# Mixture-of-experts tail in half-size units of plain float32, with token scatters interleaved between output scatters

**Profile.** How to read it: one execution, slowest core, us unless ns; L and a number is a source line. 1 busy time by engine, 2 the same in 40 slices (tenths; PEclk the granted TensorE clock), 3 DMA queues, 4 the chain that set the end, 5 groups by cost and what they waited for, 6 DMA issues and landing times.

```text
span 536.6 us, 7675 instructions
## 1 busy us (share of the span) xinstructions
PE 398.7 (74%) x1726; PEld 281.5 (52%) x1726; DVE 291.5 (54%) x1161; ACT 298.0 (56%) x627; POOL 318.4 (59%) x352
## 2 busy tenths in 40 slices
PE   1547675646479999999999698999999999990000
PEld 1437564645357666666666464666666666640000
DVE  4376768667756778757766722233233323321795
ACT  3579766656566867866774333344444444430563
POOL 5021258566575047757777777777777755565464
PEclk9976757676758999999999889899999999996555
DMA  7645431625291434635554638766666666412997
GB/s 214 207 139 156 101 131 50 207 79 144 87 306 57 144 105 139 201 116 168 174 191 150 211 129 254 243 200 190 195 194 196 206 198 196 138 39 62 316 361 241
DMA packets 73757, 91.66 MB, mean 171 GB/s; under 512 B 8457, under 2 KB 53169, under 8 KB 73713
## 3 DMA queue, kind: packets, MB, share of 16 engines
q1 hardware_dynamic: 64624, 72.42, 43.5%
q0 software_dynamic: 9088, 18.76, 10.2%
HBM read 60.02 MB, written 31.13 MB: 170 GB/s over the span
## 4 chain that ended last, share of the span: by engine, by line
PE 55%; DVE 14%; ACT 10%; issue 7%; DMA 6%; POOL 4%; SPq 2%; ACTq 0%; POOLq 0%; DVEq 0%
PE bank L1095 22%; PE bank L1084 6%; PE bank L1086 6%; PE bank L1087 6%; PE bank L1068 3%; DVE x_all L953 3%; ACT xn L479 3%; DMA y_buf<-y_dram 3%; POOL rows_dram L425 3%; PE bank L1105 3%; ACT att L523 2%; PE bank L1003 2%; PE bank L1013 1%; PE bank L980 1%; DMA xg<-rows_dram 1%
## 5 line engine op out<-in xcount | busy, mean ns | idle before, releaser
L397 POOL DMA_INDIRECT y_dram<-y_sb,dest x156 | 151.7, 973 | 61.1 <-issue 45.4
L425 POOL DMA_INDIRECT rows_dram<-pay,row_i x128 | 125.8, 982 | 82.1 <-DVE pay L662 45.2
L1095 PE MATMUL bank<-act_h,w_now 128*128 128x512 f32 x312 | 157.5, 605 | 6.9 <-DVE yT L899 6.9
L556 ACT ACTIVATE act_h<-bank,b_cols 128x512 f32<-128x512 f32 x156 | 106.3, 686 | 89.8 <-PE bank L1087 88.9
L1084 PE MATMUL bank<-xT_hi,w_now 128*128 128x512 f32 x156 | 82.3, 528 | 7.7 <-issue 6.9
L1095 PEld LDWEIGHTS bank<-act_h,w_now 128*128 128x128 f32 x312 | 58.7, 193 | 35.5 <-issue 16.7
L881 DVE TENSOR_TENSOR xT_lo<-bank,xT_hi 128x512 fp32r<-128x512 f32 x39 | 26.9, 689 | 75.7 <-ACT xT_hi L546 75.6
L1086 PE MATMUL bank<-xT_lo,w_now 128*128 128x512 f32 x156 | 63.6, 408 | 0.3 <-DVE xT_lo L881 0.3
L1087 PE MATMUL bank<-xT_hi,w_now 128*128 128x512 f32 x156 | 63.4, 407 | 0.0
L899 DVE TENSOR_SCALAR yT<-bank,b_cols 128x512 f32<-128x512 f32 x39 | 29.3, 751 | 49.3 <-PE bank L1095 45.9
L546 ACT ACTIVATE xT_hi<-bank 128x512 fp32r<-128x512 f32 x39 | 23.3, 598 | 40.5 <-PE bank L1068 40.5
(11 more groups left out here) (148 smaller groups left out, 673.1 us busy)
## 6 DMA issues: line engine op xcount, KB each, us to landing
w_now<-w_dram SPq DMA_DIRECT2D x39, 512.0 KB, 5.0
xg<-rows_dram SPq DMA_DIRECT2D x39, 260.0 KB, 3.2
w_now<-in_L_ffn_W_dram SPq DMA_DIRECT2D x39, 256.0 KB, 3.0
y_buf<-y_dram SPq DMA_DIRECT2D x16, 512.0 KB, 5.4
x_all<-in_x_dram SPq DMA_DIRECT2D x16, 256.0 KB, 4.4
adj_ring<-in_adj_dram SPq DMA_DIRECT2D x16, 256.0 KB, 4.4
w_dram<-y_sb SPq DMA_DIRECT2D x8, 512.0 KB, 3.9
out_dram<-x_all SPq DMA_DIRECT2D x16, 256.0 KB, 5.6
```

The lines of the kernel that those rows point to most:

```text
L397: pool.indirect_dma_start(y_dram, bass.IndirectOffsetOnAxis(ap=dest[:, q % DESTS, t:t + 1], axis=0), y_sb[:, q % YS, t, :], None).then_inc ...
L425: pool.indirect_dma_start(rows_dram, bass.IndirectOffsetOnAxis(ap=row_i[:, k, j * G + g:j * G + g + 1], axis=0), pay[:, j % SLOTS, g, :], ...
L556: act.activation(act_h[:, i % 2, c], bank[5 + c % 2][:], ACT.Gelu, bias=column(b1_cols, which_expert, c)).then_inc(gelu_done, 1)
L1095: pe.matmul(bank[7][:], w2_now[:, q % WS, c * P:(c + 1) * P], act_h[:, q % 2, c], start=c == 0, stop=c == C - 1).then_inc(out_done, 1)
```

**Timings so far.**

| | us |
|---|---|
| median of 3 runs | 535.31 |
| lowest, highest | 534.74, 538.9 |
| profiled execution | 538.38 |
| its span on the core | 536.6 |
| PE busy in the span | 398.7 (74%) |
| POOL busy in the span | 318.4 (59%) |
| ACT busy, DVE busy | 298.0 (56%), 291.5 (54%) |

**Computes.**

```python
def _L0_gnn_ref(input, adj, W, a):
    h = input @ W
    s = jnp.einsum('bnf,f->bn', h, a[:F_out, 0] + a[F_out:, 0])
    e = jax.nn.leaky_relu(s, 0.2)[:, :, None]
    att = jax.nn.softmax(jnp.where(adj > 0, e, NEG), axis=2)
    return jax.nn.elu(jnp.einsum('bij,bjf->bif', att, h))

def _L0_ffn_ref(x, Wg, bg, W1, b1, W2, b2):      # D=128, H=512, E=8
    xf = x.reshape(-1, D)
    top_w, top_i = jax.lax.top_k(xf @ Wg + bg, 2)
    top_w = jax.nn.softmax(top_w, axis=-1)
    w_dense = jnp.sum(jax.nn.one_hot(top_i, E) * top_w[..., None], axis=1)
    out = jnp.zeros_like(xf)
    for e in range(E):
        h = jax.nn.gelu(xf @ W1[e] + b1[e], approximate=False)
        out = out + w_dense[:, e:e + 1] * (h @ W2[e] + b2[e])
    return out.reshape(B, L, D)

x = x + _L0_gnn_ref(_layernorm(x), adj, W, a)
x = x + _L0_ffn_ref(_layernorm(x), Wg, bg, W1, b1, W2, b2)
```

**Patch.** The first 25 units remain quads, and are now all planned as full ones. The rest is 21 halves of 256 rows instead of 14 quads. A half loads W1 as it is and computes the first layer as one plain float32 product; its second layer, turns, copies and scatters have half the columns or tiles. The padding is written before the last quad, and only the halves wait for it. In the steps with quads the scatters of a batch's rows no longer go out for two batches at a time: each step has two y scatters of a quad each, and half the rows of a batch behind each (two batches in step 20, the last batch after the steps).

```diff
-    NQ = K * T // QUAD + E - 1
+    HALF = QUAD // 2
...
-    EARLY = [6, 8, 10, 12, 14]
-    PHASES = [(b, 0 if k == 0 else sure(EARLY[k - 1]), sure(b)) for k, b in enumerate(EARLY)] + [(NB, sure(EARLY[-1]), NQ)]
+    EARLY = [6, 8, 10, 12, 14, NB]
+    FULL = sure(NB)
+    NQ = FULL + (K * T - FULL * QUAD) // HALF + E - 1
+    PHASES = [(b, 0 if k == 0 else sure(EARLY[k - 1]), sure(b)) for k, b in enumerate(EARLY)] + [(NB, FULL, NQ)]
+
+    def tiles(unit):
+        return TILES if unit < FULL else TILES // 2
+
+    def rows_of(unit):
+        return tiles(unit) * P
...
@@ SyncE
-                    if batches == NB:
+                    if i == FULL:
                         sp.wait_ge(pads_out, 16 * E)
                         sp.wait_ge(spare_out, 16)
...
-                sp.dma_start(w1_now[:, i % WS].rearrange("p k h -> p (k h)").bitcast(F32),
-                             w_dram[bass.ds(whose, 1)].rearrange("o p k h -> (o p) (k h)")).then_inc(w1_here[i % WS], 16)
+                if i < FULL:
+                    sp.dma_start(w1_now[:, i % WS].rearrange("p k h -> p (k h)").bitcast(F32),
+                                 w_dram[bass.ds(whose, 1)].rearrange("o p k h -> (o p) (k h)")).then_inc(w1_here[i % WS], 16)
+                else:
+                    sp.dma_start(w1_half[:, i % WS],
+                                 W1[bass.ds(whose, 1)].rearrange("o p h -> (o p) h")).then_inc(w1_here[i % WS], 16)
...
@@ GpSimd
             def scatter_out(q):
                 pool.wait_ge(dest_made, q + 1)
                 pool.wait_ge(y_copied, q + 1)
-                for t in range(TILES):
+                for t in range(tiles(q)):
...
+            def due(t):
+                return [j for j in range(ZONE - 5, NB) if j + (7 if j < NB - 2 else 6) == t]
...
                 n = group_ending(t - 5)
-                if n is not None:
+                if n is not None and t < ZONE:
                     start, end = GROUPS[n]
...
-                        for g in range(G):
-                            for k in range(K):
-                                pool.indirect_dma_start(
-                                    rows_dram, bass.IndirectOffsetOnAxis(ap=row_i[:, k, j * G + g:j * G + g + 1], axis=0),
-                                    pay[:, j % SLOTS, g, :], None).then_inc(sent[j % SLOTS], 16)
-
-                while iterations(t) and n is None and out_next <= iterations(t)[0] - 2:
-                    scatter_out(out_next)
-                    out_next += 1
-            for q in range(out_next, NQ):
+                        scatter_rows(j, range(G))
+                if t >= ZONE:
+
+                    for half in range(2):
+                        if iterations(t)[half] >= 3:
+                            scatter_out(iterations(t)[half] - 3)
+                        for j in due(t):
+                            pool.wait_ge(placed, next(n for n, (_, end) in enumerate(GROUPS) if j < end) + 1)
+                            pool.wait_ge(normed2, j + 1)
+                            pool.wait_ge(token_set, j + 1)
+                            scatter_rows(j, range(half * G // 2, (half + 1) * G // 2))
+            for q in range(AFTER - 3, NQ):
                 scatter_out(q)
+                for j in due(STEPS) if q == AFTER - 3 else []:
+                    pool.wait_ge(placed, len(GROUPS))
+                    pool.wait_ge(normed2, NB)
+                    pool.wait_ge(token_set, NB)
+                    scatter_rows(j, range(G))
...
@@ VectorE
             def turned_low(q):
+                if q >= FULL:
+                    return
...
             plan_after(len(GROUPS) - 1)
+            plan(len(PHASES) - 1)
...
@@ TensorE
+                if q >= FULL:
+                    pe.matmul(bank[5 + c % 2][:, 0:HALF], w1_half[:, q % WS, hidden], xT[:, q % 2], start=True, stop=True).then_inc(pre_done, 1)
+                    return
                 pe.matmul(bank[5 + c % 2][:], w_high_c, xT_hi[:, q % 2], start=True, stop=False)
                 pe.wait_ge(gT_low, q + 1)
                 pe.matmul(bank[5 + c % 2][:], w_high_c, xT_lo[:, q % 2], start=False, stop=False)
                 pe.matmul(bank[5 + c % 2][:], w_low_c, xT_hi[:, q % 2], start=False, stop=True).then_inc(pre_done, 1)
...
-                pe.matmul(bank[7][:], w2_now[:, q % WS, c * P:(c + 1) * P], act_h[:, q % 2, c], start=c == 0, stop=c == C - 1).then_inc(out_done, 1)
+                pe.matmul(bank[7][:, 0:rows_of(q)], w2_now[:, q % WS, c * P:(c + 1) * P], act_h[:, q % 2, c, 0:rows_of(q)],
+                          start=c == 0, stop=c == C - 1).then_inc(out_done, 1)
```

More of the change, by code:

```diff
@@ L110, in gat_moe @@
         xT_lo = sb("xT_lo", [P, 2, QUAD], F32R)
+        xT = sb("xT", [P, 2, HALF])
+        w1_half = sb("w1_half", [P, WS, H])
         stats = sb("stats", [P, G, 6])
@@ L146, in gat_moe @@
         row_i = sb("row_i", [P, K, B], I32)
-        base_i = sb("base_i", [P, E], I32)
-        base = sb("base", [P, E])
+        base_i = sb("base_i", [P, E + 1], I32)
+        base = sb("base", [P, E + 1])
         token_i = sb("token_i", [P, B], I32)
@@ L158, in gat_moe @@
         y_in = y_buf[:, 0:AHEAD * G * K * D].rearrange("p (a g k d) -> p a g k d", a=AHEAD, g=G, k=K)
-        NR = -(-NQ // 4) * 4
+        NR = max(end - start for _, start, end in PHASES)
         quad_i = sb("quad_i", [P, NR], I32)
         quad = sb("quad", [P, NR])
-        quads = sb("quads", [P, 6, E])
+        quads = sb("quads", [P, 5, E])
         total = sb("total", [P, E])
-        taken = sb("taken", [P, E + 1])
+        at = sb("at", [P, E + 1])
+        ends = sb("ends", [P, E])
         quads_i = sb("quads_i", [P, 2, E], I32)
         past = sb("past", [P, 2, E, NR])
-        expert = sb("expert", [P, NR])
-        expert_i = sb("expert_i", [P, NR], I32)
+        expert = sb("expert", [P, NQ])
+        expert_i = sb("expert_i", [P, NQ], I32)
         start_f = sb("start_f", [P, NR])
-        start_i = sb("start_i", [P, NR], I32)
+        start_i = sb("start_i", [P, NQ], I32)
         pad_row = sb("pad_row", [P, E], I32)
@@ L254, in u_bank, with landed @@
             return 6 if j % 2 and j + 2 < ZONE else 1
+        def landed(q):
+            return 16 * sum(tiles(k) for k in range(q % YS, q + 1, YS)) if q >= 0 else 0
         def phase_of(quad):
@@ L316, in _ @@
                     for e in range(E):
-                        at = sp.snap(pad_at[e], min_val=0, max_val=E * REGION - QUAD)
-                        sp.dma_start(rows_dram[bass.ds(at, QUAD), :].rearrange("(p t) c -> p (t c)", t=TILES),
+                        at_row = sp.snap(pad_at[e], min_val=0, max_val=E * REGION - QUAD)
+                        sp.dma_start(rows_dram[bass.ds(at_row, QUAD), :].rearrange("(p t) c -> p (t c)", t=TILES),
                                      pad[:, e].rearrange("p t c -> p (t c)")).then_inc(pads_out, 16)
@@ L333, in _ @@
                 wait(sp, dest_made, i - LOADS + 1)
-                at = sp.snap(start_at[register_of(i)], min_val=0, max_val=E * REGION + (SPARE - 1) * QUAD)
-                sp.dma_start(xg[:, s].rearrange("p t c -> p (t c)"),
-                             rows_dram[bass.ds(at, QUAD), :].rearrange("(p t) c -> p (t c)", t=TILES)).then_inc(xg_in[s], 16)
+                at_row = sp.snap(start_at[register_of(i)], min_val=0, max_val=E * REGION + (SPARE - 1) * QUAD)
+                sp.dma_start(xg[:, s, 0:tiles(i)].rearrange("p t c -> p (t c)"),
+                             rows_dram[bass.ds(at_row, rows_of(i)), :].rearrange("(p t) c -> p (t c)", t=tiles(i))).then_inc(xg_in[s], 16)
                 whose = sp.snap(of_expert[register_of(i)], min_val=0, max_val=E - 1)
                 wait(sp, pre_done, (i - WS + 1) * C)
-                sp.dma_start(w1_now[:, i % WS].rearrange("p k h -> p (k h)").bitcast(F32),
-                             w_dram[bass.ds(whose, 1)].rearrange("o p k h -> (o p) (k h)")).then_inc(w1_here[i % WS], 16)
+                if i < FULL:
[4 more added lines that the diff above has]
+                                 W1[bass.ds(whose, 1)].rearrange("o p h -> (o p) h")).then_inc(w1_here[i % WS], 16)
                 wait(sp, out_done, (i - WS + 1) * C)
@@ L345, in _ @@
             for s in range(YS):
-                sp.wait_ge(scattered[s], 16 * TILES * len(range(s, NQ, YS)))
+                sp.wait_ge(scattered[s], landed(max(q for q in range(NQ) if q % YS == s)))
             def fetch(j):
@@ L368, in _ @@
             pool.memset(ones[:], 1.0)
-            pool.memset(taken[:], 0.0)
             pool.memset(reset[:], 1.0)
@@ L372, in _ @@
             pool.iota(rev_i[:], pattern=[[-1, E]], base=E, channel_multiplier=0)
-            pool.iota(base_i[:], pattern=[[REGION, E]], base=0, channel_multiplier=0)
+            pool.iota(base_i[:], pattern=[[REGION, E + 1]], base=0, channel_multiplier=0)
             pool.iota(token_i[:], pattern=[[K * G * N, NB], [K, G]], base=0, channel_multiplier=K * G)
@@ L381, in _ @@
             pool.memset(reset[:, :, 0:1], 0.0)
```

(63 more changed lines are left out.)

**Effect.** New time over old: 1.0096, so slower.

The changed kernel takes 542.15 us (median of 8 runs, 540.65 to 544.54), the kernel before in the same runs 536.51 us: a ratio of 1.0096, with a 95% interval of 1.0065 to 1.0128. It is 1% slower, where 532 us, a little faster, was predicted; 542.15 us lies inside the predicted range, and the direction is what was wrong. The traced execution took 541.58 us with a span of 539.8 us, 3.2 us above the span before.

A forecast was written before the change was run, and what follows sets the result against it. GpSimd's scatters were taken to set the pace first, TensorE from about 336 us at 7.11 us a quad. The terms -17 - 5 + 15 + 3 + 2 gave -2 to -3 us: 532 us, range 516 to 545.

The forecast's parts named there:

- The rows go out late and hold up the gathers: In steps with quads, 16 scatters take 20.4 us against TensorE's 17 to 18; quad 21 begins near 359: +15 us.
- The padding ahead of quad 24, +3 us: Before quad 24: the eight pad writes now stand there and cost +3 us.
- The halves, -17 us and +2 for their loads: TensorE's end: 21 halves take 82 us where 14 quads took 99.5, -17 us; register loads and gathers, +2 us.
- Fewer scatters behind the last copy, -5 us: At the very end: half as many scatters follow the last copy, 4 of 1.27 us less, -5 us.
- The strongest way to slower: In the tail: SyncE's three transfers per half stretch it from 3.9 to 4.7 us, giving the 17 us back: 549 us.

**Why the prediction was wrong, though most of its terms were right.**

The main cause of the outcome is the new order of GpSimd's scatters. Put into the kernel with quads alone, it takes the time from 537.77 to 562.85 us (+25.1). The halves alone, with the old order, take it to 521.63 us (-16.1). Together they measure +5.6 us, not the +9.0 that the two add up to: in the kernel with halves the order costs 20.5 us. Of these, 14.0 us go when only the rows of each step are put ahead of its y scatters (528.15 us instead of 542.15); the other 6.5 us are a longer wait at the end of the program. The prediction, 532 us or 3 us faster, had the halves and the late rows with the right signs, and nothing for the end.

- **The rows go out late and hold up the gathers: right.** The forecast was that the rows for quad 17 would be out near 324 us, that quad 17 would be turned near 330 and quad 21 near 359. The trace shows 320.4, 328.59 and 358.72. Two quads' y scatters of four each and the eight of a batch's rows make 16 scatters of 1.27 us in a step, 20.4 us, where TensorE took about 17 us for two quads before. GpSimd falls further behind from step to step: quad 9 is turned 0.1 us later than before, quad 13 6.3 us and quad 17 18.9 us. What TensorE waits for is queued behind what nobody waits for. The forecast's +15 us came out as +13.4, because it had put quad 21 of the kernel before at 343.6 us; the trace has 345.30, a beat lengthened by a lower clock behind the wait for quad 20.
- **The padding ahead of quad 24, +3 us: right, and a little more.** Quad 24 is 3.3 us late, and 1.6 us more go at a lower clock behind it. With the padding spread over four quads the kernel took 536.45 us. By quad 24's turn the forecast had +18 us; the traces have 366.64 before and 383.34 after, +16.7.
- **The halves, -17 us and +2 for their loads: the beat was right, the sum too good.** A half takes 3.98 us against the 3.9 forecast, and 21 of them 16.0 us less than 14 quads. From quad 24's turn to the last copy into the y buffers, though, 114.5 us became 103.8, only 10.8 us less, where the forecast had 15. Of the 5.2 us between 16.0 and 10.8, 1.6 are the lower clock behind quad 24's wait and 2.9 are three waits of 0.9 to 1.0 us for VectorE's bias copy, two where quads and halves meet and one among the halves; the rest is not traced to a line. The +2 us for loads and gathers did not show: no half waited for its gather.
- **Fewer scatters behind the last copy, -5 us: right in kind, too small.** The forecast counted four scatters fewer; three instead of eight start behind the last copy. From there to the first load of y rows it was 13.1 us (481.16 to 494.29) and is 5.9 us (487.10 to 492.96): -7.3.
- **A term that was not in the sum: GpSimd's drain at the end of the program, +5.1 us.** This is the step that failed: the sum stopped where the last y rows were scattered, as if all behind it took as long as before. The drain went from 4665 to 9725 ns, and SyncE's wait at the last barrier from 1.0 to 6.1 us. Without it the traces add up to +16.7 - 10.8 - 7.3 - 0.5 = -1.9 us (0.5 us is the shorter stretch from the first y load to the drain); with it to +3.2, as the spans differ. The medians differ by 2.4 us more, since the execution traced before was one of the slower ones of its kernel, and the one traced after a little faster than its median.
- **That -1.9 us stands next to the forecast's -2 to -3 us is in part luck.** The halves gave 4.2 us less than forecast; the late rows cost 1.6 us less and the last scatters gave 2.3 us more, and these nearly cancel.
- **The strongest way to slower, a half stretched to 4.7 us by SyncE's transfers: it did not happen.** The halves run at 3.98 us without a wait for a gather.

What makes the drain longer is shown only as far as the order, with one traced execution of each kernel. The three kernels with the old order have 2.5 to 4.7 us: in quads, in halves, and in halves with more waits. All five kernels in which every step has its own rows and y scatters have 9.7 to 10.5 us, rows first or not. Neither the number of scatters (284 with 4.7 and with 10.5 us, 270 with 2.5 and with 9.7), nor the waits in GpSimd's program, nor the length of its idle stretch accounts for it. What GpSimd does in that time stays open.

**What to carry to other kernels.**

When an engine that works in order is behind, sort its queue by who waits: rows that gate a gather go ahead of results that only free a buffer, even if both are late. Measure the two halves of a change apart before you sum them; here -16 us were hidden under +20 to +25. And look at the last instruction of every engine up to the final barrier: a term that sits behind the last output can turn the sign of a small sum.

**What the runs showed of the hardware.**

- GpSimd's drain at the end of the program took 2.5, 2.5 and 4.7 us with one order of its scatters and 9.7, 9.7, 10.1, 10.1 and 10.5 us with the other. SyncE's wait at the last barrier was 0.2 us with the drains of 2.5 us, 1.0 us with that of 4.7, and 6.1 to 6.9 us with the long ones.
- A scatter of 128 rows occupied GpSimd for 0.97 us, the next followed 0.30 us later, and the data of the last row of batch 13 landed 2.46 us after its scatter began. The Trainium skill, "Perfetto Trace Analysis", section "DMA Instruction — SWDGE (GPSIMD)", says that the end the profiler gives for such an instruction is that of writing the descriptors and not of moving the data; the trace agrees, with 0.97 against 2.46 us.
- A delay of 3.3 us in one gather cost a further 1.6 us: behind it the granted clock was 0.68 from 383.34 to 388.0 us, between its two levels of 1.2 and 2.4 GHz, after 1.00 from 366 to 380 us, and the four transposes of a turn took 1.11 us, where they take 0.44 us on the beat.
